# The image embedding of the later tiles as three one-pass products of high and low parts

## The edit

From the seventh pair on (PH = 6, tiles 12 to 21) an embedding is computed by parts. ScalarE copies the pair's images (128x1332 values) into one of two float32r buffers, the high parts; VectorE subtracts them from the images and writes the remainder over the images. The token weights (128x1152) are split once in the same way, at step 4 on ScalarE and step 5 on VectorE. Each of the 6 float32 products of a tile becomes three float32r products: high by high, high by low, low by high. The buffers lie where later stages keep other tiles. ScalarE makes the high parts of pair n at step 2n-3, VectorE the low parts at step 2n-2, ahead of its own work of that step.

```diff
+                def images_high(n):
+                    act.wait_ge(x_in[n % NX], 16 * (n // NX + 1))
+                    if n >= PH + 2:
+                        act.wait_ge(emb_done, 2 * (n - 2) + 2)
+                    nc.scalar.copy(xhi[n % 2][:, :, :], xin[n % NX]).then_inc(xhi_done, 1)
...
+                act.wait_ge(head_w, 16)
+                act.wait_ge(ld_tokw, 16)
                 for s in range(2, NT):
                     tokens_high(s - 2)
+                    if s == 4:
+                        nc.scalar.copy(wth[:, :, :], wtok).then_inc(wth_done, 1)
+                    if s >= 2 * PH - 3 and s % 2 == 1 and s + 3 < NT:
+                        images_high((s + 3) // 2)
                     if 5 <= s < 11:
                         weights_high(s - 5)
...
+                def images_low(n):
+
+                    dve.wait_ge(xhi_done, n - PH + 1)
+                    nc.vector.tensor_tensor(xlo[n % NX][:, :, :], xin[n % NX], xhi[n % 2][:, :, :].bitcast(fp32),
+                                            ALU.subtract).then_inc(xlo_done, 1)
...
                 for s in range(FIRSTS + 1):
+                    if s >= 2 * PH - 2 and s % 2 == 0 and s + 2 < NT:
+                        images_low((s + 2) // 2)
                     embed_out(s)
+                    if s == 5:
+                        dve.wait_ge(wth_done, 1)
+                        nc.vector.tensor_tensor(wtl[:, :, :], wtok, wth[:, :, :].bitcast(fp32), ALU.subtract).then_inc(wtl_done, 1)
                     if s >= 3:
                         tokens_low(s - 3)
                     if s >= 1:
...
+                    elif j == 0 and n < PH:
+                        pe.wait_ge(x_in[n % NX], 16 * (n // NX + 1))
                     elif j == 0:
-                        pe.wait_ge(x_in[n % NX], 16 * (n // NX + 1))
+                        pe.wait_ge(xlo_done, n - PH + 1)
+                        pe.wait_ge(wtl_done, 1)
                     if t == FIRSTS:
 
                         pe.wait_ge(qk_out, HC - 1)
                     elif t >= 2:
                         pe.wait_ge(h_done, t - 1)
+                    cols = slice(j * TT, (j + 1) * TT)
+                    if n >= PH:
+                        for k in range(KF):
+                            for x, w in ((xhi[n % 2], wth), (xhi[n % 2], wtl), (xlo[n % NX], wth)):
+                                last = mm(bank[emb_bank(t)][0:TT, 0:D], x[:, k, cols], w[:, k, :],
+                                          start=(k == 0 and w is wth and x is not xlo[n % NX]), stop=(k == KF - 1 and x is xlo[n % NX]))
+                        last.then_inc(emb_done, 1)
+                        return
                     for k in range(KF):
```

More of the change, by code:

```diff
@@ L102, in vit_tower_kernel @@
             pass
+        NX, PH = 4, 6
+        XE = KF * W2T
+        with nc.sbuf_tensor("xlo_all", [P, NX, KF, W2T], fp32r) as xlo_all:
+            xlo = [xlo_all[:, n, :, :] for n in range(NX)]
         w1x = sb("w1x", [P, E, W1N])
@@ L107, in vit_tower_kernel @@
         sb("w1_rest", [P, WB - (E + 2) * W1N - 288])
-        NX, KH0 = 4, 2
-        XE = KF * W2T
+        KH0 = 2
         xin = [wb[:, n * XE:(n + 1) * XE].rearrange("p (k t) -> p k t", k=KF) for n in range(NX)]
@@ L176, in vit_tower_kernel @@
             bo = sbb("bo", [TT, D])
+            with nc.sbuf_tensor("wtl", [P, KF, D], fp32r) as wtl:
+                pass
             vs = [sbb(f"vs{j}", [TT, H, DH]) for j in range(2)]
@@ L179, in vit_tower_kernel @@
                 pass
-            pr = [sbb(f"pr{j}", [TT, H, TT]) for j in range(2)]
+            pr = [sbb("pr0", [TT, H, TT])]
+            with nc.sbuf_tensor("xhi0", [P, KF, W2T], fp32r) as xhi0:
+                pass
+            pr.append(sbb("pr1", [TT, H, TT]))
             mx = [sbb(f"mx{j}", [TT, H]) for j in range(2)]
             rinv = [sbb(f"rinv{j}", [TT, H]) for j in range(2)]
+            with nc.sbuf_tensor("xhi1", [P, KF, W2T], fp32r) as xhi1:
+                xhi = [xhi0, xhi1]
             with (nc.sbuf_tensor("pt0", [TT, HB, TT], fp32) as pt0, nc.sbuf_tensor("pt1", [TT, HB, TT], fp32) as pt1,
@@ L195, in vit_tower_kernel @@
             rsb = [sbb(f"rsb{j}", [TT, 1]) for j in range(2)]
-            with nc.sbuf_tensor("xn0", [TT, D], fp32) as xn0, nc.sbuf_tensor("xn1", [TT, D], fp32) as xn1:
+            with (nc.sbuf_tensor("xn0", [TT, D], fp32) as xn0, nc.sbuf_tensor("xn1", [TT, D], fp32) as xn1,
+                  nc.sbuf_tensor("wth", [P, KF, D], fp32r) as wth):
                 xn = [xn0, xn1]
@@ L252, in vit_tower_kernel @@
             head_x, head_w, x_in = semb("head_x"), semb("head_w"), [semb(f"x_in{n}") for n in range(NX)]
+            wth_done, wtl_done, xhi_done, xlo_done = semb("wth_done"), semb("wtl_done"), semb("xhi_done"), semb("xlo_done")
             mva_done, rsa_done, mvb_done, rsb_done = semb("mva_done"), semb("rsa_done"), semb("mvb_done"), semb("rsb_done")
```

## The computation

```python
p = x.reshape(bsz, c, step, KERNEL, step, KERNEL).transpose(0, 2, 4, 1, 3, 5).reshape(bsz, step * step, c * KERNEL * KERNEL)
h = jnp.einsum('blf,hf->blh', p, W) + b                        # 768 -> 192
h = jnp.concatenate([cls_tok for each image, h], axis=1)       # 37 tokens per image
h = h + attention(layernorm(h))
h = h + experts(layernorm(h))
```

## Where the time went without the edit

| what | before |
|---|---|
| time, median of 3 (lowest, highest) | 543.5 us (542.9, 544.46) |
| the profiled execution, its own time / span in the trace | 543.22 us / 541.5 us |
| granted TensorE clock, mean | 0.995 of full speed |
| busy: PE, PEld | 524.4 us (97%), 496.7 us (92%) |
| busy: DVE, ACT, POOL | 350.0 us (65%), 257.1 us (47%), 183.8 us (34%) |
| DVE busy in slices 2, 3, 4, 5 of 40 (13.5 us each, in tenths) | 7, 9, 6, 7 |
| ACT busy in the same slices | 4, 6, 3, 3 |
| PE busy in the same slices | 9, 9, 9, 9 |
| embedding products (L1132), 264 instructions, first to last | 4.6 to 64.1 us, 49.2 us busy |

### Profiler output for the unedited kernel

How to read it: one execution, slowest core, us unless ns; L and a number is a source line. 1 busy time by engine, 2 the same in 40 slices (tenths; PEclk the granted TensorE clock), 3 DMA queues, 4 the chain that set the end, 5 groups by cost and what they waited for, 6 DMA issues and landing times.

```text
span 541.5 us, 13836 instructions
## 1 busy us (share of the span) xinstructions
PE 524.4 (97%) x4707; PEld 496.7 (92%) x4708; DVE 350.0 (65%) x1055; ACT 257.1 (47%) x671; POOL 183.8 (34%) x213
## 2 busy tenths in 40 slices
PE   8999999999999999999999999899999999999992
PEld 7989989999999999999999988889999999999991
DVE  3796779676867768687968786566453545353520
ACT  0463354555555554555454545344444445444451
POOL 6332200123424141523325151764344333333333
PEclk9999999999999999999999999999999999999998
DMA  8873093001101010101001750454223332333222
GB/s 326 210 245 133 4 306 51 9 14 27 23 24 33 9 34 8 34 9 33 17 25 41 257 164 15 73 110 67 45 33 58 42 53 43 44 44 43 36 23 22
DMA packets 31595, 37.71 MB, mean 70 GB/s; under 512 B 8474, under 2 KB 27448, under 8 KB 31032
## 3 DMA queue, kind: packets, MB, share of 16 engines
q1 hardware_dynamic: 19002, 23.65, 15.3%
q0 software_dynamic: 11968, 8.09, 11.2%
q10 hardware_dynamic: 576, 5.31, 2.6%
HBM read 25.93 MB, written 11.03 MB: 68 GB/s over the span
## 4 chain that ended last, share of the span: by engine, by line
PE 83%; DVE 10%; issue 2%; ACT 1%; POOL 1%; DMA 1%; DVEq 0%; ACTq 0%; POOLq 0%
PE bank L1345 16%; PE bank L1310 12%; PE bank L1156 10%; PE bank L1132 8%; PE bank L1305 7%; PE bank L1250 7%; PE bank L1172 5%; PE bank L1235 4%; PE bank L1191 4%; PE bank L1223 4%; DVE rinv L804 2%; DVE pr L807 2%; PE bank L1184 2%; DMA wb<-in_tok_wt 1%; PE bank L1265 1%
## 5 line engine op out<-in xcount | busy, mean ns | idle before, releaser
L489 POOL DMA_INDIRECT out<-yout,idx x44 | 69.4, 1577 | 110.3 <-DMA out<-yout,idx 47.8
L613 ACT ACTIVATE hidt<-bank,w1f 128x128 f32<-128x128 f32 x264 | 73.1, 376 | 60.6 <-PE bank L1310 60.6
L1345 PE MATMUL bank<-w2s,hidt 128*128 x528 | 93.4, 327 | 0.8 <-DVE ysum L976 0.8
L1345 PEld LDWEIGHTS bank<-w2s,hidt 128*128 128x128 f32 x528 | 84.9, 190 | 1.2 <-issue 1.2
L439 POOL DMA_INDIRECT queue<-xr,sli x44 | 63.5, 1444 | 64.4 <-issue 62.5
L1156 PE MATMUL bank<-xpar,wpq 128*128 128x222 f32 (+1 forms) x660 | 82.9, 279 | 0.4 <-issue 0.2
L1156 PEld LDWEIGHTS bank<-xpar,wpq 128*128 128x128 f32 (+1 forms) x660 | 76.7, 191 | 1.9 <-ACT qk L570 0.5
L1310 PE MATMUL bank<-x,w1f 128*128 128x128 f32 x528 | 69.1, 281 | 0.0
L1310 PEld LDWEIGHTS bank<-x,w1f 128*128 128x128 f32 x528 | 63.1, 191 | 3.5
L976 DVE TENSOR_TENSOR ysum<-bank,b2s 128x192 f32<-128x192 f32 x44 | 15.7, 358 | 73.4 <-PE bank L1345 73.2
L570 ACT COPY qk<-bank 128x444 f32<-128x444 f32 x66 | 35.0, 530 | 56.0 <-PE bank L1156 55.9
(11 more groups left out here) (190 smaller groups left out, 817.1 us busy)
## 6 DMA issues: line engine op xcount, KB each, us to landing
wb<-in_xt SPq DMA_DIRECT2D x10, 666.0 KB, 6.7
xq<-queue SPq DMA_DIRECT2D x44, 97.0 KB, 2.1
w1x<-in_w SPq DMA_DIRECT2D x1, 3072.0 KB, 11.7
w2s<-in_w ACTq DMA_DIRECT2D x1, 2880.0 KB, 9.8
out<-h SPq DMA_DIRECT2D x21, 83.2 KB
w2s<-in_w ACTq DMA_DIRECT2D x1, 1728.0 KB, 6.6
w1x<-in_w SPq DMA_DIRECT2D x6, 256.0 KB, 10.8
wb<-in_w_qkv SPq DMA_DIRECT2D x1, 1152.0 KB, 10.4
```

The costliest lines, as they stand in the source:

```text
L489: nc.gpsimd.indirect_dma_start(out=acc[:, :], out_offset=bass.IndirectOffsetOnAxis(idx[u][:, :], 0), in_=yout[u][:, :], in_offset=None, bo ...
L613: last = nc.scalar.activation(hidt[v][:, c, :], bank[1 + 2 * v + c % 2][:, c // 2 * P:(c // 2 + 1) * P], ACT.Gelu, bias=w1f[u % 4][:, F + ...
L1345: last = mm(bank[y_bank(t)][:, 0:D], hidt[u % 2][:, k, :], w2_f[:, bass.ds(e * (KH * D) + k * D, D)], start=(k == 0), stop=(k == KH - 1))
```

## Timing with the edit

The edit cost 1.1% of the run time.

The changed kernel takes 548.75 us (four runs, 548.23 to 549.55), the kernel before beside it 543.26 us (four runs, 542.90 to 544.46): a ratio of 1.0109 with a 95% interval of 1.0092 to 1.0127, 5.5 us more. The profiled run of the changed kernel took 548.23 us, its span is 546.0 us.

The account below looks back on a forecast made before the run. VectorE was taken to set the pace until the projections begin, TensorE behind step 13. Weights 1.0, pairs six and seven 2.9 and products -0.4 summed to +3.5 us: 547.0 us, 8 in 10 between 544.8 and 549.2.

Parts of the forecast that it names:

- VectorE sets the pace until the projections begin: Embedding stage before the projections near 40 us: VectorE's work sets the pace, so work added to it there moves the end.
- 2.9 us for the subtractions of pairs six and seven: Steps 10 and 12, VectorE saturated: two subtractions of about 1.5 us each, 3.0 us less 0.1 of small gaps.
- hidden, as ScalarE's copies: The other three pairs' subtractions fall with the projections, where VectorE idles; they and ScalarE's copies were taken as costing nothing.
- 1.0 us for the weights' split: Step 5, VectorE 0.7 busy: of 1.34 us for subtracting the weights, 1.0 us estimated on the path.
- The other three pairs hidden: Three later pair subtractions come with the projections, where VectorE idles (slice 4 is 0.6), and were taken as hidden.
- -0.4 us for the one-pass products: Eight tiles behind step 13, TensorE setting the pace: 18 one-pass products per embedding, -1.0 to +1.3 us, likeliest -0.4.
- the 101 ns: Time of a one-pass product on TensorE, scaled by columns from 117 ns; an embedding would take 1.82 us.

## Looking back

### Why the direction and size were right, and what was sized wrongly

**The measured 5.5 us.** The changed kernel takes longer because the splits of pairs six and seven were put into the one stretch in which VectorE had no time to spare, where their images came late and ScalarE's copy of them held up another copy that VectorE needed. From the first transposes to the first projection it took 33.2 us instead of 26.8. With the split begun at pair eight instead, all else as changed, that stretch took 28.0 us and the kernel the same time as before (ratio 1.0002, 0.9984 to 1.0020). Some 5.2 us of the trace thus hang on those two pairs.

**VectorE sets the pace until the projections begin: right, but not at every step.** The prediction read this from VectorE's rows without a gap and from transposes that began 0.06 us behind a norm. After the change the chain of waits runs through VectorE from 34.9 to 42.6 us, where before it ran through TensorE. At step 10, ahead of that, it runs through a load and through ScalarE.

**2.9 us for the subtractions of pairs six and seven: the term that was sized wrongly.** The prediction counted VectorE's time for two subtractions of about 1.5 us and took ScalarE's copies as hidden. Each subtraction did take 1.54 us, as the row of equal width had it. The Trainium skill, page "VectorE: DVE Perf Modes", section "The TRN2 errata — SBUF-src ops pay a fixed extra latency per instruction", has a formula for a float32 tensor_tensor add, (N + 151) / 0.96 ns, which gives an estimate of 1545 ns for 1332 columns; the trace agrees with 1530 to 1545 ns. What was left out was whether the images are there two steps before their embedding, and what waits behind ScalarE's copy of them. Their load waits in SyncE's order behind the read-back of the bias rows, whose write took 12 us; they landed at 31.9 us, ScalarE waited 2.4 us for them and VectorE 2.2 us for ScalarE. The trace of before could have said so. Timelines of SyncE (one row for five loads, the first at 27.26 us), ScalarE and VectorE there:

```profile
27.26 11.10 SPq L307 DMA_DIRECT2D wb<-in_xt  x5
...
30.64 0.83 ACT L558 CAST wpq<-resid 2x768 fp32r<-2x768 f32 x1
...
31.57 0.36 DVE L728 TENSOR_TENSOR resid<-bank,wb 111x192 f32<-111x192 f32 x1
```

The load was issued at 27.26 us there too, behind the same read-back, and VectorE was at step 10 from 31.5 us on. ScalarE's copy of the first bias rows ended 0.10 us before VectorE wrote tile 10 over them, so whatever was put ahead of that copy on ScalarE had next to no room. The loss with these two pairs came to 5.2 us; the parts are read from single profiles, and that of the images differed by about a microsecond between two of them:

| part | us | shown by |
|---|---|---|
| images late, step 10 | 2.6 | ScalarE's copy of pair six starts 19.7 us after the first transposes; 17.8 with the load issued ahead of the read-back; 17.1 where it found them landed |
| ScalarE's copy ahead of the bias rows, step 10 | 1.2 | with the images landed in time, tile 10 still starts 20.1 us after the first transposes, 19.0 with the weights' split alone; VectorE waits 1.2 us for ScalarE |
| subtraction of pair seven on VectorE, step 12 | 1.4 | from tile 10 to tile 12 on VectorE: 5.85 us, 4.48 with the subtraction cut to 6 elements on a partition |

The subtraction of pair six cost nothing that shows: it ended at 34.81 us and ScalarE's copy of the bias rows at 34.82, and with it or with it cut away tile 10 came 3.0 us after ScalarE began to copy the images. What it would cost with ScalarE out of the way no run shows. So of the predicted 2.9 us about half was there, that of pair seven, and the prediction's "hidden, as ScalarE's copies" was wrong for the copy of pair six, which with its late images cost 3.8 us.

**1.0 us for the weights' split: right.** The prediction took 1.0 of 1.34 us as on the path. With that split alone TensorE waited 1.0 us for the norm, and the stretch was 1.2 us longer. In time it is within the noise (ratio 1.0008, 0.9993 to 1.0024).

**The other three pairs hidden: right.** With only these pairs and the weights split, the stretch behind the first projection was 1.3 us shorter than before.

**-0.4 us for the one-pass products: too small a gain.** An embedding took 1.75 us (97 ns a product) where TensorE sets the pace, 1.95 before; that is below the 101 ns that the prediction had as its lowest; the stretch behind the first projection was 1.4 us shorter, of which 0.3 us showed with the weights' split alone too. The Trainium skill, page "FP8 and Floating Point Precision", section "TensorE Precision Notes", says that true float32 takes four passes. Three passes for four would make 1.46 us of 1.95 (an estimate from that page); the trace has 1.75, so each pass was dearer than a quarter of a float32 product.

**Not foreseen: the expert loop.** It took 1.1 us more in 14 passes, with the same instructions: 0.4 us at its entry and 0.7 us at its turns, of two passes each, where VectorE started 0.12 us later than before. All three other kernels that split pairs six to ten had it too (123.0 us); those that split fewer pairs, or none, had 121.9 to 122.1, and so had the kernel before with 120 more products on TensorE ahead of the loop (122.0). Which property of the changed program does it stays open.

**The half clock: seen, but off the path.** After its 3.7 us wait TensorE was granted 0.54 of full speed for 3.7 us, and an embedding took 3.4 us. With the wait filled by other products the clock stayed at 1.00 and the time was the same (548.6 us).

The time lies 1.75 us above the forecast of 547.0, near the top of its range (544.8 to 549.2). In the trace 2.3 us too little for pairs six and seven (5.2 less 2.9), 0.2 for the weights and 1.1 for the loop stand against 1.0 us of gain that was not counted: 2.6 us, of which the medians show 1.75. Direction and place were right: the time was lost at the steps where pairs six and seven are split. That the size came so near is in part luck. By the ways that the prediction had counted (weights 1.2, pair seven 1.4, products -1.4) the trace has +1.2 us; the 3.8 us at step 10 came by the late images and ScalarE's order and not by the subtraction, and the loop was not foreseen.

### What to carry to other kernels

When work moves to an earlier step, ask of each of its inputs when it lands, not only what the operation costs on the engine: here a load that had come early enough for the embedding came 2.6 us too late for a copy that was put some steps ahead of it. Work for an engine that sets the pace belongs behind the stretch in which it does: three of five splits were free and paid for themselves, two cost 5.2 us. And an engine that looks half idle, as ScalarE here, can still hold the path when a copy is put ahead of something that another engine waits for: look how long before its use that something was ready, here 0.10 us.

### What the runs showed of the hardware

- A one-pass float32r product of 128x111 by 128x192 took 97 ns back to back at full clock, a float32 one 325 ns (1.95 us for six), 3.3 times as much. At the lower clock (granted 0.54 over the window, which fits the level of 1.2 GHz) the one-pass product took 187 ns.
- The clock fell after TensorE had sat idle for 3.7 us, and was full again from 40.4 us on. With the images loaded earlier the wait was 1.8 us and the clock fell as well (0.65 from 36.7 to 40.4 us); with the subtractions cut away too it was 1.2 us, and the clock stayed at 1.00.
- The later of two writes of 9 KB each to memory took 12 us from issue to landing while other loads went through, and SyncE waited 11.2 us for it with what stood behind in its order. In the profiles of the other kernels that wait was 6.7 to 11.2 us.
- The same loop took 1.1 us more in 14 passes when the program ahead of it changed, 0.7 us of it by a start of VectorE that came 0.12 us later at each turn.
